# Attention and spline FFN on one core: last projections in float32, spline tables halved in one copy a level, row factors made ahead of the writes

### Which function is being tuned?

```python
# x: (4, 512, 256) float32; 64 heads-by-reshape give 4 attention groups of width 64; F = 256
x = x + layernorm(attn(layernorm(x)))          # attn: q, k, v, softmax, feats @ Wo + bo
# second half, y = layernorm(x):
xn = layernorm(y) * gamma + beta
tile_idx = argmax over the 8 tiles of the best cluster of (sign(xn) @ tile_sigs.T)   # 64 tiles of 4 features
x_slice = the 4 features of that tile
mn, mx = minimum and maximum of x_slice over all tokens that chose the tile
u = clip((x_slice - mn) / (mx - mn + 1e-8), 0, 1 - 1e-6)
gi = int(u * 16)
delta = (bases[tile, j, gi] + slopes[tile, j, gi] * (u * 16 - gi)) * output_scale[tile]
x = x + layernorm(y + delta written at the 4 features)
```

### Which lines change?

The last two groups (7 and 8, one row tile each) are projected from float32 features and float32 weights, the bias is put into the bank by a matmul of a row of ones with bo, and no high and low parts and no copy to attn are made; statistics and residual read the bank. The signs are announced for each of the two feature halves. The three bf16 parts of tmm are read as the upper halves of float32 values, without casts. The wait for the last scales moves from ahead of lohi to ahead of the sums over delta. The bits of the halving are bf16 and made for bases and slopes together, and one copy a level moves both. The parts of the row factors are 4 and 12 row tiles instead of 6 and 10, the second is made after the first write, and GpSimd makes row pairs 4 and 7 instead of 3 and 6.

```diff
@@ -37,8 +37,9 @@
 GT = 2
-PARTS = [(0, 6), (6, NT - 6)]
-ROWS_BY_POOL = (3, 6)
+PARTS = [(0, 4), (4, NT - 4)]
+ROWS_BY_POOL = (4, 7)
+BIAS_FIRST = NT - 2
 WARM_UP = 20
@@ -173,6 +174,7 @@
         ones_b = sb("ones_b", [2, P], BF16)
+        ones_f = sb("ones_f", [1, P])
         kmax = sb("kmax", [P, GT])
@@ -204,13 +206,12 @@
-        tmm = sb("tmm", [NTILE, 2])
-        tmm_rest = sb("tmm_rest", [NTILE, 2])
-        tmm_b = sb("tmm_b", [NTILE, 3, 2], BF16)
+        tmm = sb("tmm", [NTILE, 3, 2])
+        tmm_b = tmm[:].rearrange("q k e -> q (k e)").bitcast(BF16).rearrange("q (s w) -> q s w", w=2)[:, :, 1]
         lohi = sb("lohi", [P, NT, 2])
         u16 = sb("u16", [P, NT, DS])
-        bit = sb("bit", [P, 2, NT, DS])
+        bit = sb("bit", [P, 2, NT, 2, DS], BF16)
         delta = sb("delta", [P, NT, DS])
@@ -261,6 +262,7 @@
         nsl_ready = sem("nsl_ready")
+        ones_ready = sem("ones_ready")
         acc_ready, accT_ready, tmm_ready, lohi_filled = (sem("acc_ready"), sem("accT_ready"),
@@ -274,7 +276,8 @@
                     "va": (v_ready, 2 * i + 1), "vb": (v_ready, 2 * i + 2),
-                    "rb": (spread_copied, i + 1), "o": (o_copied, i + 1), "yt": (sign_ready, i + 1),
+                    "rb": (spread_copied, i + 1),
+                    "o": (o_copied, i + 1) if i < N_GROUPS - LAST_FEW else (x1_ready, i + 1), "yt": (sign_ready, KC * (i + 1)),
                     "key": (onehot_ready, i + 1), "oht": (onehotT_ready, i + 1), "ga": (gathered, i + 1)}[name]
@@ -360,11 +363,13 @@
                     pool.tensor_tensor(r12[:, r], vt[2][:, r], mhalf[:, r], ALU.pow).then_inc(x1_scale, 1)
-                    chain(pool.tensor_scalar(nm1[:, r], mv1[:, r, 0], -1.0, None, ALU.mult))
                 r = slice(n, n + size)
+                if last_group == N_GROUPS - 1:
+                    few = slice(NT - LAST_FEW, NT)
+                    pool.tensor_scalar(nm1[:, few], mv1[:, few, 0], -1.0, None, ALU.mult)
                 chain(pool.tensor_scalar(vt[3][:, r], mv1[:, r, 1], EPS, None, ALU.add))
@@ -494,9 +499,9 @@
                 for c in range(KC):
-                    ins = act.activation(signT[:, c, 0:size * P], ps[:, c * GT * P:c * GT * P + size * P],
-                                         ACT.Sign, bias=gbT[:, 1, c:c + 1], scale=gbT[:, 0, c:c + 1])
-                ins.then_inc(sign_ready, 1)
+                    act.activation(signT[:, c, 0:size * P], ps[:, c * GT * P:c * GT * P + size * P],
+                                         ACT.Sign, bias=gbT[:, 1, c:c + 1],
+                                         scale=gbT[:, 0, c:c + 1]).then_inc(sign_ready, 1)
@@ -562,7 +567,7 @@
                         normalize_y(i)
-                    elif name == "feats":
+                    elif name == "feats" and i < N_GROUPS - LAST_FEW:
                         feats_high(i)
@@ -660,19 +665,31 @@
                 j, at = next((j, n - n0) for j, (n0, size) in enumerate(GROUPS) if n0 <= n < n0 + size)
-                if at == 0 and j >= 1:
+                if at == 0 and 1 <= j < N_GROUPS - LAST_FEW + 1:
                     dve.wait_ge(featsT_ready, j)
+                elif at == 0 and j >= 1:
+                    await_fill("o", j - 1)
                 dve.tensor_tensor(featsT[:, :, at, :], psV[:, 0:F].rearrange("p (c q) -> p c q", c=KC),
             def feats_low(j):
+                if j >= N_GROUPS - LAST_FEW:
+                    return
                 size = GROUPS[j][1]
+            def attn_of(j, i):
+
+                if j < N_GROUPS - LAST_FEW:
+                    return attn[:, i, :]
+                return psX[bank_of("o", j)][:, i * F:(i + 1) * F]
+
             def attn_copy(j):
+                if j >= N_GROUPS - LAST_FEW:
+                    return
                 size = GROUPS[j][1]
@@ -683,9 +700,12 @@
                 n, size = GROUPS[j]
-                dve.wait_ge(o_copied, j + 1)
+                if j < N_GROUPS - LAST_FEW:
+                    dve.wait_ge(o_copied, j + 1)
+                else:
+                    await_fill("o", j)
                 for t in range(size):
-                    ins = dve.bn_stats(st6a[:, t, :], attn[:, t, :])
+                    ins = dve.bn_stats(st6a[:, t, :], attn_of(j, t))
                 chain(ins)
@@ -695,7 +715,7 @@
                 for i in range(size):
-                    ins = dve.scalar_tensor_tensor(out=x1[:, n + i, :], in0=attn[:, i, :],
+                    ins = dve.scalar_tensor_tensor(out=x1[:, n + i, :], in0=attn_of(j, i),
                                                    scalar=ra[:, n + i:n + i + 1], in1=x_in[:, n + i, :],
@@ -783,6 +803,7 @@
                 dve.memset(ones_b[:], 1.0)
+                dve.memset(ones_f[:], 1.0).then_inc(ones_ready, 1)
                 dve.wait_ge(ssgn_ready, 1)
@@ -819,14 +840,11 @@
             dve.wait_ge(accT_ready, 1)
-            chain(dve.tensor_reduce(tmm[:], psT[0:NTILE, 0:2 * P].rearrange("p (e n) -> p e n", e=2),
+            chain(dve.tensor_reduce(tmm[:, 0, :], psT[0:NTILE, 0:2 * P].rearrange("p (e n) -> p e n", e=2),
                                     AX.X, ALU.min))
-            chain(dve.tensor_copy(tmm_b[:, 0, :], tmm[:]))
-            chain(dve.tensor_tensor(tmm_rest[:], tmm[:], tmm_b[:, 0, :], ALU.subtract))
-            chain(dve.tensor_copy(tmm_b[:, 1, :], tmm_rest[:]))
-            dve.tensor_tensor(tmm_b[:, 2, :], tmm_rest[:], tmm_b[:, 1, :], ALU.subtract).then_inc(tmm_ready, 1)
-
-            dve.wait_ge(scales_ready, N_GROUPS - N_LATE + 1)
+            chain(dve.tensor_tensor(tmm[:, 1, :], tmm[:, 0, :], tmm_b[:, 0:2], ALU.subtract))
+            dve.tensor_tensor(tmm[:, 2, :], tmm[:, 1, :], tmm_b[:, 2:4], ALU.subtract).then_inc(tmm_ready, 1)
+
             dve.wait_ge(lohi_filled, 1)
@@ -843,29 +861,32 @@
+            def bits(half):
+
+                return chain.mark(dve.tensor_scalar(bit[:, half.bit_length() % 2],
+                                                    u16[:].unsqueeze(2).broadcast_to([P, NT, 2, DS]), float(half), None,
+                                                    ALU.is_ge))
+
+            def halve(half):
+                pieces = G[:, :, TG:TG + 2 * DS * GRID].rearrange("p n (j g) -> p n j g", j=2 * DS)
+                mask = bit[:, half.bit_length() % 2].rearrange("p n e j -> p n (e j)").bitcast(U16)
+                return chain.mark(dve.copy_predicated(pieces[:, :, :, 0:half],
+                                                      mask.unsqueeze(3).broadcast_to([P, NT, 2 * DS, half]),
+                                                      pieces[:, :, :, half:2 * half]))
+
             half = GRID // 2
-            bit_at = chain.mark(dve.tensor_scalar(bit[:, half.bit_length() % 2], u16[:], float(half), None, ALU.is_ge))
+            bit_at = bits(half)
             copied_at = bit_at
             while half:
-                now = bit[:, half.bit_length() % 2]
-
-                def halve(first):
-                    pieces = G[:, :, first:first + DS * GRID].rearrange("p n (j g) -> p n j g", j=DS)
-                    return dve.copy_predicated(pieces[:, :, :, 0:half],
-                                               now.bitcast(I32).unsqueeze(3).broadcast_to([P, NT, DS, half]),
-                                               pieces[:, :, :, half:2 * half])
-
                 chain.after(bit_at)
-                rest_at = chain.mark(dve.scalar_tensor_tensor(out=u16[:], in0=now, scalar=-float(half), in1=u16[:],
+                rest_at = chain.mark(dve.scalar_tensor_tensor(out=u16[:], in0=bit[:, half.bit_length() % 2, :, 0, :],
+                                                              scalar=-float(half), in1=u16[:],
                                                               op0=ALU.mult, op1=ALU.add))
-                chain.mark(halve(TG))
+                chain.after(copied_at)
+                copied_at = halve(half)
                 if half > 1:
-
                     chain.after(rest_at)
-                    bit_at = chain.mark(dve.tensor_scalar(bit[:, (half // 2).bit_length() % 2], u16[:],
-                                                          float(half // 2), None, ALU.is_ge))
-                chain.after(copied_at)
-                copied_at = chain.mark(halve(TS))
+                    bit_at = bits(half // 2)
                 half //= 2
@@ -874,6 +895,7 @@
+            dve.wait_ge(scales_ready, N_GROUPS - N_LATE + 1)
             sum_at = chain.mark(dve.scalar_tensor_tensor(out=sq[:], in0=xs1[:], scalar=2.0, in1=delta[:],
@@ -893,9 +915,8 @@
                                            scalar=-1.0 / F, in1=moved[:], op0=ALU.mult, op1=ALU.add))
-            by_act, by_pool = 0, 0
-            for k, (n0, size) in enumerate(PARTS):
-
+            def factors(k):
+                n0, size = PARTS[k]
                 r = slice(n0, n0 + size)
@@ -906,18 +927,22 @@
-                for i in range(n0 // 2, (n0 + size) // 2):
-                    if i in ROWS_BY_POOL:
-                        by_pool += 2
```

(47 more changed lines are left out.)

### What did one profiled run look like?

One profiled execution on the slowest core, in us unless ns is written; L12 is line 12 of the kernel. 1 busy time (PEld: TensorE's weight loads), 2 busy tenths in 40 slices (PEclk: granted clock), 3 DMA queues, 4 the chain that ended last, 5 costly groups with the idle time before them and its releaser, 6 DMA issues.

```text
span 239.8 us, 4449 instructions
## 1 busy us (share of the span) xinstructions
PE 178.4 (74%) x1494; PEld 136.5 (57%) x1494; DVE 170.4 (71%) x464; ACT 130.3 (54%) x299; POOL 76.2 (32%) x186
## 2 busy tenths in 40 slices
PE   3699798898889889988888998889868955530000
PEld 3577576587667767766666786658546733210000
DVE  2629944477776368897976698488694688977755
ACT  2524766556568654856676557767747533400072
POOL 0220300001312112384234244435442745472343
PEclk9979999999999999999999999999997996555555
DMA  5832000000000000000000000000000000000035
GB/s 162 238 133 76 1 0 0 4 0 0 3 0 3 0 3 0 3 4 0 0 3 0 3 0 0 5 0 3 0 0 3 0 0 4 1 1 0 0 131 219
DMA packets 5174, 6.00 MB, mean 25 GB/s; under 512 B 2080, under 2 KB 3488, under 8 KB 5152
## 3 DMA queue, kind: packets, MB, share of 16 engines
q1 hardware_dynamic: 4464, 5.56, 7.0%
q10 hardware_dynamic: 688, 0.17, 0.3%
HBM read 3.63 MB, written 2.10 MB: 24 GB/s over the span
## 4 chain that ended last, share of the span: by engine, by line
PE 53%; DVE 20%; ACT 9%; issue 7%; POOL 6%; DMA 2%; DVEq 0%; POOLq 0%; SPq 0%; ACTq 0%
PE psV L1069 13%; PE psT L1054 12%; PE psS L1036 8%; ACT probsT L527 6%; PE psX L944 5%; PE psX L945 5%; PE psX L946 5%; DVE nmax L645 3%; DMA x_in<-in_L_attn_x 2%; DVE G L854 2%; DVE x L698 2%; PE psX L992 1%; POOL r L440 1%; POOL rows_b L444 1%; DVE xnT_lo L622 1%
## 5 line engine op out<-in xcount | busy, mean ns | idle before, releaser
L520 ACT ACTIVATE probs<-psS,nmax 128x512 f32<-128x512 f32 x64 | 44.3, 691 | 44.0 <-DVE nmax L645 43.8
L645 DVE TENSOR_REDUCE nmax<-psS 128x1 f32<-128x512 f32 x64 | 43.4, 681 | 26.9 <-PE psS L1036 26.8
L1054 PE MATMUL psT<-cst,probs 128*128 128x128 f32 x256 | 41.4, 285 | 13.5 <-ACT probsT L527 13.5
L1054 PEld LDWEIGHTS psT<-cst,probs 128*128 128x128 f32 x256 | 27.5, 142 | 23.8 <-ACT probs L520 15.7
L1069 PE MATMUL psV<-probsT,V 128*64 128x128 f32 x512 | 35.9, 283 | 4.6 <-ACT probsT L527 2.6
L1069 PEld LDWEIGHTS psV<-probsT,V 128*64 128x64 f32 x512 | 28.3, 139 | 16.0 <-ACT probsT L527 9.1
L527 ACT COPY probsT<-psT 128x512 f32<-128x512 f32 x52 | 30.5, 586 | 9.2 <-PE psT L1054 6.6
L403 POOL COPY rwide<-rrec 128x256 f32<-128x256 f32 x16 | 9.0, 563 | 51.4 <-DVE rrec L656 51.4
L1036 PE MATMUL psS<-k_lo,q_hi 64*128 64x512 f32 x64 | 16.5, 495 | 1.0 <-ACT probs L520 0.5
L393 POOL TENSOR_TENSOR pick<-yn,onehot 128x256 f32<-128x256 f32 x16 | 10.4, 670 | 16.5 <-DVE onehot L728 16.1
L575 ACT ACTIVATE rows_b<-x,c 128x256 f32<-128x256 f32 x12 | 6.1, 588 | 16.6 <-DVE c L904 16.6
(11 more groups left out here) (164 smaller groups left out, 433.0 us busy)
## 6 DMA issues: line engine op xcount, KB each, us to landing
out_dram<-rows_b SPq DMA_DIRECT2D x8, 256.0 KB, 2.1
x_in<-in_L_attn_x SPq DMA_DIRECT2D x3, 512.0 KB, 3.4
x_in<-in_L_attn_x SPq DMA_DIRECT2D x2, 256.0 KB, 3.6
wq<-in_L_attn_Wq SPq DMA_DIRECT2D x1, 256.0 KB, 5.1
wk<-in_L_attn_Wk SPq DMA_DIRECT2D x1, 256.0 KB, 5.4
wv<-in_L_attn_Wv SPq DMA_DIRECT2D x1, 256.0 KB, 5.6
wo<-in_L_attn_Wo SPq DMA_DIRECT2D x1, 256.0 KB, 5.1
cst<-in_shape_constants ACTq DMA_DIRECT2D x1, 160.0 KB, 3.2
```

The lines of the kernel that those rows point to most:

```text
L520: act.activation(probs[:, g % NP, :], psS[g % NS][:], ACT.Exp, bias=nmax[:, g % 8:g % 8 + 1], scale=1.0, accum_out=rsum[:, n % 4, h:h + 1] ...
L645: dve.tensor_reduce(nmax[:, g % 8:g % 8 + 1], psS[g % NS][:], AX.X, ALU.max, negate=True).then_inc(max_ready, 1)
L1054: ins = pe.transpose(psT[:, k * P:(k + 1) * P], probs[:, g % NP, k * P:(k + 1) * P], ident)
```

### How long did it take before?

| | |
|---|---|
| time, median of 3 (lowest to highest) | 241.3 us (240.56 to 241.32) |
| profiled execution, its own time | 241.58 us |
| its span | 239.8 us |
| busy: PE, DVE, ACT, POOL | 178.4, 170.4, 130.3, 76.2 us |
| granted TensorE clock, slice from 198 to 204 us | 0.6 of full speed |
| the same, from 204 us to the end | 0.5 |

### What did the forecast say?

The prediction took a dependency chain, not a busy engine, to bound the kernel, with a serial tail behind the last groups. Its terms, 1.2 - 0.9 - 0.4 - 1.4 = -1.5 us from 241.3, gave 239.8 us, range 238.2 to 241.6.

### What happened to the run time?

New time over old: 1.0108, so slower.

The changed kernel takes 242.41 us (median of 20 runs, 240.47 to 244.0); the kernel before took 240.32 us on the same chips (median of 20, 237.73 to 241.44). The ratio is 1.0108, with a 95% interval of 1.0075 to 1.0141. It is slower by about 1.1%, where 239.8 us was forecast, in a range of 238.2 to 241.6.

What follows compares the result with a forecast made beforehand.

Steps and rivals of the forecast that it cites:

- the held bank: Last projections: the last one waits for group 7's residual, so the turn of group 6 starts 1.8 us late.
- the split signs: Key sums of groups 6 and 8: two short matmuls are taken out, about 0.3 us each.
- the length of the last projection: Last projection on TensorE: three float32 products of 256 columns as six transpose-sized pieces, about 1.5 us.
- strongest way to the other side: Last projections: float32 products cost double at half clock, turn over 3 us late, no halving gain; 242.3 us; slower 0.15.
- The halving: Halving copies: each merged copy saves only its fixed part, the wait on each bit is exposed; net 0.4 us saved.
- The minima and lohi: Tail up to lohi: two casts leave the tmm chain, 0.4 us; lohi no longer waits for GpSimd, 0.5 us.
- the row factors and writes: End of kernel: early factors let ScalarE's twelve rows run through; VectorE's writes end near 235.8, saving 1.4 us.
- The first term: Last projections up to the last key maximum: late turn of group 6 less the split signs' saving, net plus 1.2 us.

### Why was the prediction wrong?

**The main cause.** The changed kernel is 1.1% slower (ratio 1.0108, interval 1.0075 to 1.0141) because the last two projections stay in their PSUM bank until the residual has read them, while they are made by longer float32 products. The two share one bank of the rotation, so the last projection can't start before the residual of the group before has ended, and the turn of group 6 stands behind it in TensorE's fixed order. The residual ended at 199.38 us, bias matmul and float32 product then took 3.0 us at 1.2 GHz, and the turn started at 202.46, where its input had been ready since 198.48: 3.98 us of waiting, against 0.15 in the kernel before. Two experiments show it. With the float32 products kept but put in two PSUM banks that nobody else used by then, the kernel took 236.19 us against 238.6 for the kernel before, ratio 0.9906. With the products by high and low parts and the early copy put back, it took 236.36 us, ratio 0.9906 as well. Either one takes the whole loss away. It takes both to make it, as the time from the start of the last weighted sums to the key maximum of group 6 shows (in the kernel before it was 9.95 us):

| the rest as in the changed kernel | bank freed early, or banks of their own | bank held until the residual |
|---|---|---|
| products by high and low parts | 9.76 us (freed at the copy) | 10.83 us (bias left out) |
| float32 products | 9.66 us (banks of their own) | 13.82 us; 12.04 without the bias matmul |

**The direction of the mechanism was right.** The prediction said that the held bank would make the last projection wait for the residual and the turn wait for the projection. It priced this term, less what the split signs give back, at +1.2 us; measured up to the last key maximum it was +3.95. So the failed step is the size of this term, and it was too small in three places.

**First, the length of the last projection: 3.0 us and not 1.5.** The prediction took a product of 256 columns for two float32 transposes of 128 columns, 0.25 us each, and three such products for 1.5 us. From start to start, one product of 256 columns took 0.53 us at the full clock and 0.94 us at the half clock, and the bias matmul of a single row 0.63 and 1.15 us, so the three made 1.15 + 1.87 = 3.02 us. The clock doesn't explain the miss: the four transposes in 0.99 us from which the prediction started ran at a granted clock of 0.58 (199.5 to 200.6 us of the kernel before), and in the changed kernel four took 1.06 us at 0.50, so two transposes make 0.53 us where one product took 0.94. Transposes aren't products. The prediction's strongest way to the other side, "the float32 products cost twice that at the half clock", then 242.3 us, had the right length, 3 us, but for a wrong reason, since the half clock was already in its 1.5 us. That 242.3 lies so near to the 242.41 measured is in part luck as well: it was counted from 241.3 us, and the kernel before took 240.32 in the comparison. The Trainium skill's "FP8 and Floating Point Precision" (TensorE Precision Notes) gives a true float32 product four passes through the array. The trace shows each as two records. Four passes of 256 columns, at one column a clock cycle, would be 0.43 us at 2.4 GHz and 0.85 us at 1.2 GHz (an estimate from that page, the column a cycle being assumed), somewhat below the 0.53 and 0.94 us measured.

**Second, the first of the two projections was put at nothing.** It is longer too, 1.8 us against 1.0 for the parts, and in VectorE's order the features of the last row tile now wait for its end (VectorE idled for 2.04 us there). So the input of the turn came 0.36 us later. The residual that frees the bank was forecast to end near 199.9 us, 7.2 us after the start of the last weighted sums; it ended after 8.0, and after 7.63 in the kernel before. This is 0.8 us of the miss. With the bias matmul left out it ended after 7.35 us, and with products by parts in a held bank after 6.44.

**Third, the last projection holds its bank too, and that was left out.** The turn of the onehot of group 6 needs this bank, waited 2.00 us for the residual of group 8, and held up the turn of yn of group 7 behind it: that one started 2.30 us after the key maximum of group 6, against 1.73 in the kernel before and 1.78 with banks of their own. These 0.6 us ate what the split signs gave behind that key maximum, so that this stretch, forecast some 0.3 us shorter, was 0.08 longer.

**The clock.** The granted clock was 1.00 while the first of the two products ran, fell to 0.50 during 3.9 us without any matmul, and was 0.50 when the second came. With banks of their own the same second product ran 4 us earlier, at a clock of 1.00, in 1.75 us. So the delay carried the product into the half clock. That the held bank made the clock fall is not shown: with only the parts of the change for the minima and the row factors put into the kernel before, where the bank is freed at the copy, the clock was at 0.50 for the whole last projection (195.0 to 196.3 us), and in the kernel before it fell just behind that projection. Held bank and float32 length were told apart by holding the bank with products by parts: the turn then waited 2.42 us behind its ready input. Some 2.3 us of the wait are thus the bank's alone, and 1.6 more come with the float32 products. In the key maximum the bank alone is worth only 1.07 us (10.83 against 9.76), because the input was ready earlier.

**The halving had the wrong sign.** The prediction expected one copy a level in place of two to save 0.4 us, by the fixed part of a copy and less the wait on each bit; it lost 0.72 us (5.48 against 4.76 us from first bit to delta). The stretches that the copies fill shrank by only 0.2 us in sum: 1.55 against 1.64 us at the first level, 0.91 against 0.99 at the second, 0.57 against 0.61 at the third, 0.74 against 0.72 at the last. The two short instructions ahead of the second to fourth copies took 1.3 us in sum instead of 0.4, since the next bit was formerly made between the two copies. With two copies a level put back the stretch was 4.78 us.

**What was right.** The minima and lohi gave 0.90 us (forecast 0.9), the row factors and writes 1.32 (forecast 1.4). These parts alone, put into the kernel before, took it from 240.1 to 236.16 us, ratio 0.9899 (0.9837 to 0.9961), and shortened the stretch behind the last weighted sums by 2.24 us. Splitting the signs brought 0.3 us at group 6, from the start of the turn to the key maximum (3.09 to 2.77 us), and 0.2 at group 8 (2.18 to 1.99), where some 0.3 at each was forecast.

**The sum.** Forecast: +1.2 - 0.9 - 0.4 - 1.4 = -1.5 us. Found: +3.95 up to the last key maximum, -0.90, +0.76 up to r3, -1.53 behind it: +2.28 us. The first term is short by 2.8 us (1.5 by the last projection, 0.8 by the first, the rest mostly by the second hold), and the halving by 1.1. The 0.21 us by which the stretch behind the last write is shorter also came with the parts for the minima and the row factors alone (2.42 against 2.63 us).

### What carries over to other kernels?

Letting a consumer read a PSUM bank in place of a copy saves the copy and lengthens the hold: list which fill takes that bank next, and what stands behind that fill in the engine's order, before counting the saving. Price the work behind the wait by rows of the same kind of instruction at the clock that the trace grants there, and count the longer instruction wherever it now stands, the first as well as the last. Two independent copies that hide a short dependent step between them can be quicker than one merged copy that exposes it, as here by 0.7 us.

### What did the runs show of the hardware?

A float32 matmul over a single row (the bias, 1x256) costs no less than one over 128 rows: from start to start 0.63 us against 0.53 at the full clock, 1.15 against 0.94 at the half clock. Four float32 transposes of 128 columns took 1.06 us at the half clock, so per column a float32 product cost nearly twice a transpose. One predicated copy with a 16-bit mask was hardly quicker than the two with 32-bit masks that it replaced: 1.71 us for 1024 elements against 0.94 for 512, and 1.10 us for 512 elements in pieces of four against 0.64 for 256 in such pieces. Copies overlap in the trace; up to the next instruction behind them the stretches were 1.55 against 1.64 us and 0.91 against 0.99.
